# DLRM tower on one core: ids spread over partitions by TensorE, one-hots of two fields in one VectorE instruction, both fields of a piece together on TensorE, K blocks loaded in steps

### Which function is being tuned?

```python
e = stack([tbl_f[ids[:, f]] for f in range(32)], axis=1)     # 512 x 32 x 64
p, q = e[:, ROW], e[:, COL]                                  # the 496 pairs of fields
kp = einsum('bpj,ipj->bpi', p, kernel)                       # kernel 64 x 496 x 64
z = sum(kp * q, axis=-1)                                     # 512 x 496
h = concatenate([z, dense_ctx], axis=1)                      # 512 x 512
h = maximum(h @ W_top1 + b_top1, 0)
h = maximum(h @ W_top2 + b_top2, 0)
y = h @ W_top3
```

### Which lines change?

The ids of the six small fields are loaded once as 6 rows of 512. VectorE turns them to numbers, TensorE multiplies each row with a constant that selects it (`spread`), so that the ids stand on all 128 partitions in the PSUM slots, and ScalarE copies them to SBUF. The six small tables come from one array, 4 KB from two tables for a partition, and the second stage's load is issued before the K blocks. A one-hot now holds a piece for both fields of a stage (125x1024); two of stage 4's eight pieces are made on ScalarE in two activations. TensorE runs the two fields of a piece one after the other. Six `fields` steps stand at other places in the order, and from stage 7 on the K loads wait for transposes that TensorE has ended.

```diff
+DVE_PIECES = (8, 8, 6)
+FIELDS_AT = {0: 0, 1: 2, 2: 2, 3: 2, 4: 3, 5: 5, 6: 5}
-            stage.insert(max(0, len(stage) - FIELDS_AHEAD), ("fields", l + 1))
+            stage.insert(FIELDS_AT.get(l, len(stage) - FIELDS_AHEAD), ("fields", l + 1))
...
 def one_hot_schedule(order):
-    before = {0: [(0, 0), (0, 1)]}
-    for s, l in enumerate(ONE_HOT_STAGES):
-        if s:
-            at = order.index(("fields", l))
-            before.setdefault(max(1, at - 3), []).append((s, 0))
-            before.setdefault(max(1, at - 2), []).append((s, 1))
-    return before
+    at = {step: i for i, step in enumerate(order)}
+    return {at["fields", 0]: [("hot", 0, 0, 5), ("low", 0), ("hot", 0, 5, 8), ("hot", 1, 0, 4)],
+            at["block", 1, 0]: [("hot", 1, 4, 8), ("low", 1)],
+            at["block", 2, 0]: [("hot", 2, 0, 2)],
+            at["block", 2, 1]: [("hot", 2, 2, 4)],
+            at["block", 3, 0]: [("hot", 2, 4, 6), ("low", 2)]}
...
             def small_loads(s):
-                for n in (2 * s, 2 * s + 1):
-                    sp.dma_start(small_raw[0:SMALL_P, n, :], tables[SMALL_FIELDS[n]].rearrange(
-                        "(p c) d -> p (c d)", c=SMALL_C)).then_inc(small_in[s], 16)
-                sp.dma_start(ids_all[:, 2 * s:2 * s + 2, :].rearrange("p f b -> p (f b)"),
-                             small_ids[s:s + 1, :].broadcast_to([P, 2 * B])).then_inc(small_in[s], 16)
+                for rows in (slice(0, 112), slice(112, SMALL_P)):
+                    sp.dma_start(small_raw[rows, 2 * s:2 * s + 2, :].rearrange("p f n -> p (f n)"),
+                                 small_tables[rows, 2 * s * B:2 * (s + 1) * B]).then_inc(small_in[s], 16)
...
+            sp.dma_start(id_rows, small_ids).then_inc(id_rows_in, 16)
             sp.dma_start(row_no[0:SMALL_P, :], row_numbers).then_inc(row_no_in, 16)
             small_loads(0)
+            small_loads(1)
...
             load_k(1)
-            small_loads(1)
             load_k(2)
-            load_k(3)
             small_loads(2)
-            for l in range(4, STAGES):
+            for l in range(3, STAGES):
+                if l >= 7:
+                    sp.wait_ge(fields_turned, min((l - 5) // 2, 4))
                 load_k(l)
...
+            def copy_ids(n):
+                act.wait_ge(ids_spread, n + 1)
+                nc.scalar.copy(ids_all[:, n, :], slots[n // 2][:, (n % 2) * B:(n % 2 + 1) * B]).then_inc(ids_copied, 1)
+            def hots(s):
...
+                    nc.scalar.activation(hot[0:SMALL_P, c, :], hot_ids(s), ACT.Abs,
+                                         bias=row_no[0:SMALL_P, SMALL_C + c:SMALL_C + c + 1]).then_inc(hot_distance, 1)
...
+                    nc.scalar.activation(hot[0:SMALL_P, c, :], hot[0:SMALL_P, c, :], ACT.Relu, bias=1.0,
+                                         scale=-1.0).then_inc(hot_act_made, 1)
...
+            def hots(s, first, end):
+                dve.wait_ge(ids_copied, 2 * (s + 1))
+                for c in range(first, end):
+                    if s:
+                        dve.wait_ge(pieces_summed, SMALL_C * (s - 1) + c + 1)
+                    nc.vector.tensor_scalar(hot[0:SMALL_P, c, :], hot_ids(s), row_no[0:SMALL_P, c:c + 1], None,
+                                            ALU.is_equal).then_inc(hot_dve_made, 1)
...
+            def spread_ids():
...
+                for n in range(small_count):
+                    nc.tensor.matmul(slots[n // 2][:, (n % 2) * B:(n % 2 + 1) * B], spread[:, n, :], id_rows_r,
+                                     start=True, stop=True).then_inc(ids_spread, 1)
...
             def one_hot_products(i, l):
                 free_slot(pe, i)
+                pe.wait_ge(table_lo_made, 2 * (s + 1))
+                for c in range(SMALL_C):
...
+                    for f in (0, 1):
+                        last = nc.tensor.matmul(slots[i % PSUM_BUFS][:, f * B:(f + 1) * B],
+                                                table_parts[0:SMALL_P, f, c * 2 * D:(c + 1) * 2 * D],
+                                                hot[0:SMALL_P, c, f * B:(f + 1) * B],
+                                                start=(c == 0), stop=(c == SMALL_C - 1), skip_group_check=True)
+                    last.then_inc(pieces_summed, 1)
```

More of the change, by code:

```diff
@@ L37 @@
 TILES_PER_CHUNK = 64
-ONE_HOT_BUFS = 8
-TABLE_BUFS = 4
 BATCH = 8
@@ L102, in one_hot_schedule, with build @@
 def one_hot_schedule(order):
-    before = {0: [(0, 0), (0, 1)]}
-    for s, l in enumerate(ONE_HOT_STAGES):
-        if s:
-            at = order.index(("fields", l))
-            before.setdefault(max(1, at - 3), []).append((s, 0))
-            before.setdefault(max(1, at - 2), []).append((s, 1))
-    return before
-def build(nc, dense_rows, ids, small_ids, row_numbers, tables, k_diag_pairs, k_pairs, w1, w2, b1_b2_w3, out):
+    at = {step: i for i, step in enumerate(order)}
[4 more added lines that the diff above has]
+            at["block", 3, 0]: [("hot", 2, 4, 6), ("low", 2)]}
+def build(nc, dense_rows, ids, small_ids, row_numbers, small_tables, tables, k_diag_pairs, k_pairs, w1, w2, b1_b2_w3, out):
     order = steps()
     one_hot_before = one_hot_schedule(order)
-    table_before = {0: [(0, 0), (0, 1), (1, 0), (1, 1)], order.index(("fields", 2)) + 1: [(2, 0), (2, 1)]}
+    at = {step: i for i, step in enumerate(order)}
+    small_before = {at["fields", 0] + 1: 1, at["fields", 2] + 1: 2}
     gather_stages = [l for l in range(STAGES) if l not in ONE_HOT_STAGES]
@@ L159, in build @@
         ident = sb("ident", [P, P])
-        one_hot = sb("one_hot", [P, ONE_HOT_BUFS, B], F32R)
-        table_parts = sb("table_parts", [P, TABLE_BUFS, 2 * B], F32R)
-        row_no = sb("row_no", [P, SMALL_C])
+        hot = sb("hot", [P, SMALL_C, 2 * B], F32R)
+        table_parts = sb("table_parts", [P, 2, 2 * B], F32R)
+        row_no = sb("row_no", [P, 2 * SMALL_C])
+        id_rows = prod[0:small_count, PROD_BUFS - 1, 0:B].bitcast(I32)
+        id_rows_r = table_parts[0:small_count, 0, 0:B]
+        spread = table_parts[0:small_count, 1, 0:small_count * P].rearrange("p (n m) -> p n m", m=P)
         shared = sb("shared", [P, max(KC1 * B + KC1 * H1 + KC2 * H2 + B, 2 * small_count * B)])
@@ L168, in build @@
         small_raw = shared[:, 0:small_count * B].rearrange("p (f n) -> p f n", n=B)
-        ids_all = shared[:, small_count * B:2 * small_count * B].bitcast(I32).rearrange("p (f b) -> p f b", b=B)
+        ids_all = shared[:, small_count * B:2 * small_count * B].rearrange("p (f b) -> p f b", b=B)
         dense_sb = shared[:, KC1 * (B + H1) + KC2 * H2:KC1 * (B + H1) + KC2 * H2 + B]
@@ L193, in build @@
         select_made = sem("select_made")
+        id_rows_in = sem("id_rows_in")
+        id_rows_made = sem("id_rows_made")
+        spread_made = sem("spread_made")
+        ids_spread = sem("ids_spread")
+        ids_copied = sem("ids_copied")
         table_hi_made = sem("table_hi_made")
         table_lo_made = sem("table_lo_made")
-        one_hots_made = sem("one_hots_made")
-        one_hots_used = sem("one_hots_used")
+        hot_dve_made = sem("hot_dve_made")
+        hot_distance = sem("hot_distance")
+        hot_act_made = sem("hot_act_made")
+        pieces_summed = sem("pieces_summed")
         fields_turned = sem("fields_turned")
@@ L216, in k_block, with dve_hots, act_hots, hot_ids @@
             return k_sb[c * D:(c + 1) * D, first_block[l] + k, :]
+        def dve_hots(s, c):
+            return sum(DVE_PIECES[:s]) + c + 1
+        def act_hots(s, c):
+            return sum(SMALL_C - n for n in DVE_PIECES[:s]) + c - DVE_PIECES[s] + 1
+        def hot_ids(s):
+            return ids_all[0:SMALL_P, 2 * s:2 * s + 2, :].rearrange("p f b -> p (f b)")
         def pair_made(eng, l):
@@ L227, in free_slot @@
             if i < PSUM_BUFS:
+                eng.wait_ge(ids_copied, 2 * (i + 1))
                 return
@@ L262, in _ @@
             load_k(1)
-            small_loads(1)
             load_k(2)
-            load_k(3)
             small_loads(2)
-            for l in range(4, STAGES):
+            for l in range(3, STAGES):
+                if l >= 7:
+                    sp.wait_ge(fields_turned, min((l - 5) // 2, 4))
                 load_k(l)
-            sp.wait_ge(one_hots_used, SMALL_C * small_count)
+            sp.wait_ge(pieces_summed, SMALL_C * len(ONE_HOT_STAGES))
             sp.dma_start(w1_sb, w1.rearrange("(c p) n -> p c n", p=P)).then_inc(weights_in, 16)
@@ L297, in _, with table_hi @@
         def _(act):
[L298 to L310, removed]
+            def copy_ids(n):
+                act.wait_ge(ids_spread, n + 1)
+                nc.scalar.copy(ids_all[:, n, :], slots[n // 2][:, (n % 2) * B:(n % 2 + 1) * B]).then_inc(ids_copied, 1)
+            def hots(s):
+                act.wait_ge(row_no_in, 16)
+                act.wait_ge(ids_copied, 2 * (s + 1))
+                for c in range(DVE_PIECES[s], SMALL_C):
```

(82 more changed lines are left out.)

### Where does the old version spend its time?

The page is one execution under the profiler, slowest core; times in us unless marked ns, Lnnn a source line. Parts: engine busy times, 40 slices in busy tenths (PEclk is TensorE's granted clock), DMA queues, the critical chain, the costliest instruction groups (busy, mean ns, idle before and its releaser), DMA issues.

```text
span 250.8 us, 2921 instructions
## 1 busy us (share of the span) xinstructions
PE 225.8 (90%) x1172; PEld 84.9 (34%) x1172; DVE 181.8 (72%) x205; ACT 19.8 (8%) x33; POOL 107.2 (43%) x110
## 2 busy tenths in 40 slices
PE   0084985999999999999999999999999999999995
PEld 0053524423333333332333333333323333333441
DVE  2097999879797777868788798787698688881021
ACT  2104130100000000000000100000000000000011
POOL 5788878777777777777777300000000000000000
PEclk9998897999999999999999999999999999999999
DMA  3979997751111111111111000000000000000000
GB/s 92 203 227 294 352 404 286 245 182 26 26 29 27 28 29 26 28 26 30 26 27 30 16 0 0 3 0 0 3 0 0 0 3 0 0 4 0 0 0 0
DMA packets 9395, 16.74 MB, mean 67 GB/s; under 512 B 3380, under 2 KB 4408, under 8 KB 9382
## 3 DMA queue, kind: packets, MB, share of 16 engines
q1 hardware_dynamic: 6054, 13.15, 16.2%
q0 software_dynamic: 3328, 3.41, 5.9%
HBM read 16.55 MB, written 0.00 MB: 66 GB/s over the span
## 4 chain that ended last, share of the span: by engine, by line
PE 78%; DVE 11%; DMA 5%; issue 2%; SPq 2%; ACT 1%; DVEq 0%
PE slot L446 39%; PE z_ps L466 23%; PE slot L480 6%; DMA shared<-small_ids 5%; DVE prod L384 4%; PE slot L421 3%; PE slot L504 3%; DVE one_hot L366 3%; PE slot L432 2%; PE slot L453 2%; DVE prod L390 1%; SPq L245 1%; DVE e_pair L373 1%; DVE table_parts L358 1%; SPq L260 1%
## 5 line engine op out<-in xcount | busy, mean ns | idle before, releaser
L384 DVE TENSOR_TENSOR prod<-slot,e_pair 128x1024 f32<-128x1024 f32 x120 | 139.8, 1218 | 34.0 <-PE slot L446 33.6
L291 POOL DMA_INDIRECT gathered<-tbl,ids_sb x104 | 106.5, 1024 | 32.7 <-issue 31.4
L446 PE MATMUL slot<-e_pair,k_sb 64*128 64x512 f32 x480 | 116.0, 609 | 1.1 <-DVE prod L390 0.7
L446 PEld LDWEIGHTS slot<-e_pair,k_sb 64*128 64x128 f32 x480 | 42.4, 186 | 66.7 <-DVE prod L384 37.1
L466 PE MATMUL z_ps<-prod,select 128*32 128x512 f32 x496 | 59.6, 599 | 0.6 <-DVE prod L384 0.4
L421 PE MATMUL slot<-one_hot,table_parts 125*128 125x512 f32 x48 | 19.1, 546 | 20.2 <-DVE one_hot L366 16.9
L466 PEld LDWEIGHTS z_ps<-prod,select 128*32 128x32 f32 x496 | 13.0, 109 | 42.0 <-DVE prod L384 22.7
L421 PEld LDWEIGHTS slot<-one_hot,table_parts 125*128 125x128 f32 x48 | 11.8, 247 | 27.5 <-issue 13.4
L366 DVE TENSOR_SCALAR one_hot<-shared,row_no 125x512 fp32r<-125x512 int32 x48 | 19.7, 485 | 0.0
L323 ACT COPY e_pair<-slot 128x512 f32<-128x512 f32 x13 | 7.6, 585 | 108.1 <-PE slot L432 108.1
L480 PE MATMUL slot<-shared 128*128 128x512 f32 x32 | 14.3, 599 | 0.0
(11 more groups left out here) (22 smaller groups left out, 19.1 us busy)
## 6 DMA issues: line engine op xcount, KB each, us to landing
gathered<-tbl,ids_sb POOLq DMA_INDIRECT x104, 2.4
shared<-small_ids SPq DMA_DIRECT2D x3, 512.0 KB
shared<-tbl SPq DMA_DIRECT2D x6, 250.0 KB
shared<-w SPq DMA_DIRECT2D x1, 1024.0 KB
k_sb<-k_pairs SPq DMA_DIRECT2D x1, 960.0 KB, 21.4
k_sb<-k_pairs SPq DMA_DIRECT2D x1, 896.0 KB, 21.6
k_sb<-k_pairs SPq DMA_DIRECT2D x1, 832.0 KB, 20.0
k_sb<-k_pairs SPq DMA_DIRECT2D x1, 768.0 KB, 19.8
```

The lines of the kernel that those rows point to most:

```text
L291: nc.gpsimd.indirect_dma_start(gathered[:, g % GATHER_BUFS, t, f, :], None, tables[field], bass.IndirectOffsetOnAxis(ap=ids_sb[:, t, field ...
L384: nc.vector.tensor_tensor(to.rearrange("p (f b) -> p f b", f=2), ps[:].rearrange("p (f b) -> p f b", f=2), other, ALU.mult).then_inc(produ ...
L446: nc.tensor.matmul(ps[:, c * B:(c + 1) * B], k_block(c, l, step[2]), e_pair[c * D:(c + 1) * D, l, :], start=True, stop=True).then_inc(form ...
```

### How fast was the old version?

| what | value |
|---|---|
| time of the profiled execution | 252.56 us |
| its span | 250.8 us |
| TensorE busy | 225.8 us (90%) |
| VectorE busy | 181.8 us (72%) |
| GpSimd busy | 107.2 us (43%) |
| ScalarE busy | 19.8 us (8%) |
| chain that ended last, by engine | PE 78%, DVE 11%, DMA 5% |

### What was predicted before the run?

TensorE was taken to bound the kernel from 60 us on, leaving only the start to win: 2.5 us (first product), 1 to 2 us (pace) and 2 us (waits), 5.5 to 6 us together; 253.62 becomes 248 us, between 243 and 252.

### Did it help?

The edit saved 2.5% of the run time.

The changed kernel takes 247.13 us (median of 4 runs, 246.07 to 247.93) beside 253.57 us before: a ratio of 0.9748, 95% interval 0.9708 to 0.9789. In a later set of six runs it was 0.9779 (0.9738 to 0.9819). The profiled run after took 247.93 us, with a span of 245.8 us for 250.8. That is 5.0 us, less than the 6.4 us between the medians: the profiled execution is the slowest of the four, with a mean granted clock of 0.984, and the fastest (246.07 us) had 1.00.

A forecast was written before the change was run, and what follows sets the result against it.

The forecast's parts named there:

- the start of TensorE's work hung on loads: Before the first product: repeated ids, one load taking 12.00 us of the chain, make TensorE wait; the change removes them from DMA queues.
- Only the first 60 us can change.: Between 60 and 150 us TensorE is busy 89.51 of 90 us and its work stays, so only the start can be won.
- The first one-hot begins near 6.5 us, the first product near 11 us, 2.5 us gained.: Start of the kernel: first one-hot near 6.5 us, not 12.79; TensorE's first product near 11 us, not 13.42; 2.5 us gained.
- The matmuls that spread the ids: On TensorE at the start: the spread fits into time in which TensorE stood idle.
- A one-hot of 1024 at 0.7 us, 22 of them 15.4 us.: On VectorE: 0.7 us each, less than two of 512 (0.81 us); 22 take 15.4 us, 4 us less of VectorE.
- Products no longer held to VectorE's pace (16 in 6.95 us), 1 to 2 us.: On TensorE's path: pieces no longer held to VectorE's pace, 16 products in 6.95 us before; 1 to 2 us gained.
- The waits before stages 2 and 4 shortened by 2 us together.: On TensorE's path: these waits shrink by 2 us together, since VectorE must still turn out one-hots, low parts and products in order.
- The strongest way to a slower end: issues of the gathers held by the new one-hots.: Stage 1's gathers on GpSimd: issues held as before (3.47 us) and one-hots of 1.22 us give 256 us; slower: chance 0.12.

### Why was the prediction right?

The prediction was 248 us, between 243 and 252, faster; measured were 247.13 us. The main cause is the one it named: the start of TensorE's work hung on loads, and these loads became short. With both old loads put back and all the rest of the change kept, the kernel took 253.08 us, a ratio to before of 0.9992 (0.9966 to 1.0018): without the new loads nothing of the gain is left. But the loads alone, put into the old kernel, gave about half of it, 0.9869 (0.982 to 0.9917) for 0.9748 or 0.9779; TensorE then waited 7.1 us for gathered rows. The other half needs the rest of the change (cheaper one-hots, new order, K loads in steps), which gives nothing on the old loads and about 1% on the new ones.

Point by point:

- *Only the first 60 us can change.* Right. At a mark with 13 blocks behind it in both kernels the changed one is 5.8 us ahead, at 54 us; 0.8 us of that are given back by 74 us, and the spans differ by 5.0 us.
- *The first one-hot begins near 6.5 us, the first product near 11 us, 2.5 us gained.* A little small: 5.33 us, 10.04 us, 3.4 us gained. The matmuls that spread the ids ran from 3.35 to 6.24 us, where TensorE had stood idle, as predicted.
- *A one-hot of 1024 at 0.7 us, 22 of them 15.4 us.* Right: 0.68 us from one to the next, 15.1 us together. With two of 512 in their place the kernel took 250.44 us (ratio 0.9888), part of it from a slow clock in some of its runs.
- *Products no longer held to VectorE's pace (16 in 6.95 us), 1 to 2 us.* Half right. The row is stage 0's, and there this failed: its 16 products took 6.95 us before and 6.74 after, with five of eight one-hots ready beforehand, because TensorE itself was slow, some 0.42 us for a product of 512 columns, where stages 2 and 4 took 3.9 us for 16. With two matmuls that only kept TensorE busy ahead of them, the same 16 took 3.88 us. Stage 2's 16 products did shrink, from 6.95 us (24.07 to 31.02, rows below) to 3.94. The second eight of them had waited for one one-hot after the other, 0.40 us each; that is what the point meant, worth an estimated 1.3 us (8 times 0.40 less 0.24). The first eight had run at a granted clock of 0.50. Stage 4's products shrank from 5.52 to 3.89 us by the clock too: 0.50 from 41 to 44 us before, 1.00 after.

```profile
24.07 3.51 PE L421 MATMUL slot<-one_hot,table_parts 125*128 125x512 f32 x8 [3.27 <-DVE one_hot L366]
...
27.84 3.18 PE L421 MATMUL slot<-one_hot,table_parts 125*128 125x512 f32 x8 [0.26 <-DVE one_hot L366]
28.54 0.19 PEld L421 LDWEIGHTS slot<-one_hot,table_parts 125*128 125x128 f32 x1 [0.21 <-DVE one_hot L366]
```

- *The waits before stages 2 and 4 shortened by 2 us together.* The two waits shrank by more (3.3 us to nothing, 3.2 to 1.2 us), but others came in their place: 1.8 us for ScalarE's copy of stage 1's fields, 2.2 us for stage 2's sums, 0.7 us each for gathered rows and before stage 3's block. TensorE also ran at half clock from 20 to 23 and from 30 to 33 us, in blocks that had run at full clock before; by the rows of the same blocks at full clock that cost about 3 us. So of the 5.0 us of the profiled pair 3.4 are the start, and all that was won behind it is 1.6 us, for the 3 to 4 us that this point and the one before promised. TensorE's clock is the term that the prediction did not have. That the sum came out near is in part luck: too much here and too little at the start cancelled.
- *The strongest way to a slower end: issues of the gathers held by the new one-hots.* It did not come. The longest issue was 1.56 us for 3.47 before, and it stood beside low parts and products; beside the first five one-hots of 1024, back to back, issues took 1.17 and 1.02 us. With the one-hots at 512 the longest was 1.99 us, with ids as integers 1.45 us, and with the new loads alone in the old kernel, where one-hots of 512 met DMA engines as full as before, 2.07 us. None of these brings back 3.47, and what held the issue in the old kernel was not settled. The Trainium skill, "SBUF — State Buffer", section "Who interferes with whom", says that GpSimd is fully blocked for the length of a VectorE instruction in a two-port mode that was issued first, and that instructions of this kind can enter such a mode. Here the issues of 1.17 and 1.02 us ended within one run of five one-hots, so at most single instructions blocked them, not the run.

What the prediction did not see is that order and gathers are part of the gain. With the old places of five fields steps the kernel took 249.82 us (0.9898), because ScalarE was at one-hots when stage 3's fields had to be copied. With tables loaded one by one it took 248.93 us (0.9843), where TensorE waited 3.6 us for stage 1's gathers (0.7 us in the changed kernel). Whether the steps of the K loads matter is open: without them 249.29 us beside 247.34 us, with overlapping intervals (0.9768 to 0.9852 and 0.9738 to 0.9819).

### What carries over to other kernels?

When a start waits for loads, look at what the chain will wait for next before counting the gain: here the loads alone gave half of the gain and left waits for gathers, until the rest of the change followed. Parts that lie behind one another in a chain each seem worth a large share of the gain when taken out alone (here 0.6 to 1.5% for each of four, 2.2 to 2.5% for all); put one part in alone as well. And look for the waits that are left: reordering ScalarE's and VectorE's work, with seven idle matmuls in TensorE's gaps, brought another 4.3 us (243.06 us).

### What did the runs show of the hardware?

- The granted clock of a stretch can read 1.00 while TensorE is at the lower of its two levels (1.2 and 2.4 GHz). From 10 to 16.8 us the changed kernel's windows say 1.00, and 16 products of 512 columns took 6.74 us, 0.42 us each, much as at a granted clock of 0.50 in the old kernel (3.51 us for eight, 24 to 27 us); after the changed kernel's clock had shown a fall and a rise, they came every 0.24 us (16 in 3.89 us). Here this was seen only ahead of the first change of clock that a trace shows. The Trainium skill, "TensorE: Matmul & The Clock Gate", section "Part 1: The HAM clock gate (the "warmup" mystery)", gives 1.2 GHz as the state in which an idle array starts, and 426.7 ns for 512 columns in it: the trace agrees, with 0.42 us.
- The same program on one chip took 246.23 to 246.69 us or 247.99 to 249.22 us, as the clock held or fell in the start. With TensorE kept busy through its waits, and these shortened, five runs lay within 0.8 us.
